# One-hots of the targets in the count loop: from VectorE to GpSimd

## The diff under test

The target one-hots are made on GpSimd, with one operation for each group of 128 edges instead of one operation for the four groups of a block. GpSimd waits for the slots (`made`) once, and for the matmuls of block j-2 before block j. TensorE waits for each group's target one-hot instead of the block's.

```diff
@@ pool_program
             for u in range(2):
                 pool.memset(Sh[u][:, :, N:NW], 1.0).then_inc(*p.up())
+            pool.wait_ge(*made.at(2))
+            for j in range(NB):
+                if j >= 2:
+                    pool.wait_ge(*mm.at(3 * (j - 1)))
+                for c in range(CH):
+                    pool.tensor_scalar(Dh[j % 2][:, c, :], g.iota_tp[:], order[:, 1, j * CH + c:j * CH + c + 1], None,
+                                       ALU.is_equal).then_inc(*target_hot.up())
             pool.wait_ge(*padded.at(16))
             pool.wait_ge(*taken.at(1))
             store_records(g, 0, EARLY)
@@ pe_counts
             u = j % 2
-            pe.wait_ge(*target_hot.at(j + 1))
             for w, (a, b) in enumerate(SPANS):
                 if j:
                     pe.wait_ge(*kept.at(3 * (j - 1) + w + 1))
                 for c in range(CH):
                     if w == 0:
+                        pe.wait_ge(*target_hot.at(CH * j + c + 1))
                         pe.wait_ge(*one.at(CH * j + c + 1))
@@ dve_onehots
             if j >= 2:
                 dve.wait_ge(*mm.at(3 * (j - 1)))
-            dve.tensor_tensor(Dh[u][:], g.iota_tp[:, None, :].to_broadcast([128, CH, TP]),
-                              order[:, 1, j * CH:(j + 1) * CH, None].to_broadcast([128, CH, TP]),
-                              ALU.is_equal).then_inc(*target_hot.up())
             for c in range(CH):
                 dve.tensor_scalar(Sh[u][:, c, 0:N], g.iota[:], order[:, 0, j * CH + c:j * CH + c + 1], None,
                                   ALU.is_equal).then_inc(*one.up())
```

## The computation

```python
edge_index = jnp.stack([src, dst])
deg = jnp.maximum(jax.ops.segment_sum(jnp.ones(dst.shape, jnp.float32), dst, num_segments=1250), 1.0)
x = x + _L0_gnn_ref(_layernorm(x, axis=-1), edge_index, L0_gnn_W, L0_gnn_b)
```

## The kernel as it stood

| | |
|---|---|
| time, median of 3 | 2846.57 us (2839.11 to 2853.45) |
| profiled execution | 2855.35 us, span 2853.6 us |
| busy over the span | PE 84%, DVE 55%, ACT 29%, POOL 21% |
| 140 to 240 us, inside the count loop | DVE 99.00 us, PE 96.88 us, ACT 55.35 us, POOL 0.14 us; granted clock of TensorE 1.00 |
| count loop | matmuls of L441 from 148.7 to 265.8 us |

### Profiler output for the unedited kernel

How to read it: one execution, slowest core, us unless ns; L and a number is a source line. 1 busy time by engine, 2 the same in 40 slices (tenths; PEclk the granted TensorE clock), 3 DMA queues, 4 the chain that set the end, 5 groups by cost and what they waited for, 6 DMA issues and landing times. The chain is left out here.

```text
span 2853.6 us, 31028 instructions
## 1 busy us (share of the span) xinstructions
PE 2397.5 (84%) x10569; PEld 1522.1 (53%) x10569; DVE 1581.5 (55%) x3576; ACT 829.6 (29%) x1868; POOL 613.0 (21%) x661
## 2 busy tenths in 40 slices
PE   3899957999964887885587999999999889959886
PEld 1356437999953666663453455444554434435443
DVE  9999554333443766676226999546983363531100
ACT  0156001111112766672112466114650200011110
POOL 0000533565303555540111000000000101012212
PEclk9999978999986988997598999999999899979998
DMA  5000555888834666661534554213531531359995
GB/s 138 1 1 20 156 159 168 285 280 261 284 85 134 194 177 184 176 168 45 180 117 170 194 170 155 91 64 119 190 117 44 186 132 54 133 189 373 381 364 195
DMA packets 169900, 466.00 MB, mean 163 GB/s; under 512 B 26365, under 2 KB 59117, under 8 KB 163888
## 3 DMA queue, kind: packets, MB, share of 16 engines
q1 hardware_dynamic: 124880, 357.25, 36.6%
q0 software_dynamic: 37808, 94.23, 12.4%
q10 hardware_dynamic: 7056, 12.55, 1.2%
HBM read 407.29 MB, written 56.44 MB: 163 GB/s over the span
## 5 line engine op out<-in xcount | busy, mean ns | idle before, releaser
L2306 PE MATMUL psum<-x_res,HH 125*128 125x512 f32 (+1 forms) x960 | 348.3, 522 | 10.6 <-DVE x_res L2510 10.0
L2306 PEld LDWEIGHTS psum<-x_res,HH 125*128 125x128 f32 x960 | 180.4, 191 | 168.1 <-issue 144.4
L849 POOL DMA_INDIRECT recd<-edge_records,edge_slots x160 | 193.4, 1209 | 246.6 <-issue 215.2
L1811 ACT ACTIVATE hg<-hg,ex 128x129 f32<-128x129 f32 x784 | 235.1, 389 | 1.6
L1645 POOL DMA_INDIRECT hg<-HT,srcidx x196 | 189.6, 967 | 133.6 <-POOLq L80 70.9
L1769 PE MATMUL psum<-hg,Dh 128*125 128x258 f32 x784 | 208.0, 424 | 10.1 <-issue 8.0
L2296 PE MATMUL psum<-W,XO 128*125 128x512 f32 x480 | 208.8, 596 | 0.0
L1769 PEld LDWEIGHTS psum<-hg,Dh 128*125 128x125 f32 x784 | 160.7, 211 | 42.7 <-issue 12.2
L1247 PE MATMUL psum<-xgT,w 128*128 128x187 f32 x1024 | 170.5, 325 | 4.0 <-issue 2.1
L1679 DVE CUSTOM_DVE_ANT_0 junk<-mb,psum 125x512 f32<-125x512 bf16 x196 | 123.1, 683 | 87.1 <-remote 75.4
L1247 PEld LDWEIGHTS psum<-xgT,w 128*128 128x128 f32 x1024 | 163.7, 192 | 8.6 <-issue 5.6
(11 more groups left out here) (568 smaller groups left out, 3971.2 us busy)
## 6 DMA issues: line engine op xcount, KB each, us to landing
w<-in_L_ffn_w SPq DMA_DIRECT2D x64, 1024.0 KB
wd<-in_L_ffn_W_down SPq DMA_DIRECT2D x24, 2560.0 KB
MK<-CT SPq DMA_DIRECT2D x80, 625.0 KB
wu<-in_L_ffn_W_up SPq DMA_DIRECT2D x8, 2730.0 KB
wd_ahead<-in_L_ffn_W_down SPq DMA_DIRECT2D x6, 2560.0 KB
rows<-ROWS POOLq DMA_DIRECT2D x24, 625.0 KB, 7.0
DH<-hot ACTq DMA_DIRECT2D x49, 250.0 KB
Dh<-DH SPq DMA_DIRECT2D x49, 250.0 KB
```

What stands on the lines that cost most here:

```text
L849: g.nc.gpsimd.indirect_dma_start(out=g.recd, out_offset=bass.IndirectOffsetOnAxis(ap=g.posi[:, c:c + 1], axis=0), in_=g.E8[:, c, :], in_of ...
L1811: ins = act.activation(heads[:, h, :], heads[:, h, :], ACT.Copy, scale=ex[j % 2][:, c, h:h + 1])
L2306: return pe.matmul(flat[:, at:at + x1 - x0], HH[:, k, h * DH + c * 128:h * DH + c * 128 + 128], z[n % 4][:, x0:x1], start=(k == 0 and i < ...
```

## Expected

VectorE was to keep bounding the count loop: 1.82 + 4 x 0.2 = 2.62 us a pass against 2.41 us, +0.21 us x 49 = +10 us, all on the path, giving 2856 us, range 2833 to 2880 us.

## On the chip

New time over old: 1.0163, so slower.

The kernel takes 2897.69 us (median of 10 runs, 2882.08 to 2904.21) against 2848.82 us before in the same comparison: a ratio of 1.0163, 95% interval 1.0139 to 1.0187. It is 49 us slower. The profiled span grew from 2853.6 to 2893.7 us, by 40.1 us.

A forecast was written before the change was run, and what follows sets the result against it.

The forecast's parts named there:

- what could be gained: Count loop: with target one-hots off VectorE and no conflict, a gain of about 0.3 us x 49 = 15 us.
- VectorE's rest: Count loop: VectorE keeps four source one-hots, 1.82 us a pass, once the target one-hot's 0.59 us is gone.
- TensorE's limit: Count loop: with only 1.82 us left on VectorE, the loop falls back on TensorE at about 2.1 us a pass.
- the two engines get in each other's way: Kernel start: VectorE's scalar comparisons beside GpSimd took 226 ns shortest, 316 median, one 1253; so GpSimd operations hold VectorE up.
- GpSimd's own work is no limit: Count loop: a 128x128 cast took 0.28 us, so GpSimd's four 128x125 operations need about 1.2 us a pass.
- who waits for whom: Count loop: each GpSimd operation holds up VectorE's source one-hots by 0.1 to 0.28 us, likeliest 0.2 us.
- the conflict: Count loop: four holds of 0.2 us lengthen VectorE's pass from 1.82 to 2.62 us, 2.2 to 2.95 at the ends.

## Review

### Why the prediction was wrong

The prediction said 2856 us, within 2833 to 2880 us; the kernel takes 2897.69 us. A pass below is one block of the count loop: four source one-hots, the target one-hots and 12 matmuls. GpSimd's operations are counted by the time from one start to the next.

**The main cause.** GpSimd now sets the pace of the count loop, and VectorE's source one-hots hold it up. A pass of the loop went from 2.41 to 3.27 us. GpSimd's four comparisons need 4 x 0.577 = 2.31 us with VectorE silent, and 3.27 us beside VectorE's source one-hots: 0.96 us of waiting. Over 49 passes the wait is 0.96 x 49 = 47 us, and the rest is (2.31 - 2.41) x 49 = -5 us, together 42 us against the 41.1 us by which the loop grew. Two runs show that the wait comes from VectorE's source one-hots. With VectorE's source one-hots left out from the third block on, a pass took 2.31 us and the kernel 0.9981 of before. With VectorE just as often at work, but reading 392 columns of PSUM instead of 1250 of SBUF, it took 2.30 us and the kernel 0.9986 of before, where the change has 1.0163.

**Right: what could be gained.** The prediction put VectorE's rest at 1.82 us and TensorE's limit at 2.1 us a pass, a gain of 15 us if GpSimd's part were free. With GpSimd's operations left out from the third block on a pass took 2.12 us and the kernel 12 us less than before (0.9939, interval 0.9918 to 0.9959). The prediction gave no row for the 2.1 us, so that it came so close was in part luck.

**Right in kind: the two engines get in each other's way.** The prediction read this from VectorE's comparisons at the start of the kernel, one of which took 1253 ns beside an iota of GpSimd. The Trainium skill states it in "SBUF — State Buffer", section "Who interferes with whom": VectorE in a fast mode that uses two ports and GpSimd share a pair of ports, and whichever comes second waits. The runs agree that the two hold each other up, and that a VectorE reading PSUM doesn't: GpSimd's comparison then stayed at 592 to 598 ns. No run shows VectorE's mode or its ports. The section also says that the one that comes first keeps the pair for its whole instruction. For comparisons of 0.577 us that doesn't fit: two of them run through VectorE's four source one-hots in a pass, and the four together take only 0.16 to 0.24 us longer.

**The step that failed first: "GpSimd's own work is no limit".** The prediction priced the comparison by a cast, 0.28 us, and four by 1.2 us a pass. With VectorE silent the comparisons start 0.577 us apart, so four take 2.31 us. That is already more than TensorE's 2.12 us. Reading the value for each partition is 0.09 us of one (0.49 us with a constant). With 64 columns in place of 125 they started 0.41 us apart, so by these two points a column costs 2.7 ns beside some 0.24 us of fixed time.

**The step that failed with it: who waits for whom.** The prediction charged the conflict to VectorE alone, 0.8 us a pass, and nothing to GpSimd. It is nearly the other way round. VectorE's four source one-hots take 2.07 to 2.15 us in a pass of the changed kernel against 1.91 us with GpSimd's comparisons left out, so they lose about 0.2 us, and VectorE then waits for TensorE for 0.88 to 1.44 us. GpSimd loses 0.96 us: its comparisons grow from 593 ns to between 816 and 1104 ns while VectorE is at work. The prediction had read the conflict from one place at the start of the kernel before. There GpSimd's iota of 1254 ns began at 4.66 us and VectorE's short comparison just after it:

```profile
L507 DVE TENSOR_SCALAR CT<-dstf x1: 1253/1253/1253, 4.8 to 4.8; 125x160 f32<-125x160 f32 x1
```

That place shows VectorE losing to a GpSimd operation already under way, and nothing of what GpSimd loses to a VectorE that is always at work.

**It takes both errors together.** With the comparison replaced by a cast and everything else as in the change, three of four casts waited too (535 to 543 ns, where the first of a block took 293 ns), yet the four took 1.75 us, a pass 2.11 us. With the comparison's own length but no conflict a pass took 2.30 us, still under the 2.41 us of before. Only the long operation and the wait together make 3.27 us.

**Open.** The comparison is lengthened by up to about 0.5 us, the cast only by 0.24 us. The runs don't say why, but there is a pattern: the waiting casts started 0.48 to 0.49 us apart, one to each source one-hot, while the comparisons that lie wholly beside source one-hots started 1.04 to 1.09 us apart, one to every two (in this row of the changed kernel, VectorE's four run from 164.26 to 166.41 us).

```profile
L418 POOL TENSOR_SCALAR Dh<-iota_tp,order x2: 1058/1080/1101, 164.4 to 165.5; 128x125 bf16<-128x125 f32 x2
```

Whether a comparison waits twice was not tested. Open too is which part of VectorE's operation does the harm, its source in SBUF, the f16 type or its 1250 columns, since the run with PSUM changed all three.

### What to carry to other kernels

Before work moves to an idle engine, price it by the same operation on that engine, not by one of the same shape: on GpSimd a comparison took 593 ns and a cast 293 ns. Then write the pass as a sum for each engine, and charge a conflict to each of the two in turn; here the engine with the least slack lost the most. A gain of 12 us stood against a loss of 49 us here, since four operations at 0.577 us left only 0.1 us for any wait in a pass of 2.41 us. About 1 us of those four is the fixed part, paid four times. One operation over all four groups, as VectorE had it, would by the same two numbers take 0.24 + 500 x 0.0027 = 1.6 us; that is an estimate far beyond the widths measured, and no run tried it.

### What the runs showed of the hardware

- GpSimd's comparison of 128x125 f32 with a value for each partition, to bf16: 593 ns, 0.577 us from one to the next; with a constant 528 ns and 0.49 us; at 64 columns 446 ns and 0.41 us. A cast of 128x125 took 293 ns at its shortest.
- Beside VectorE's 1250-column comparisons from f16 in SBUF (0.45 us apart alone) three of four casts of GpSimd took 535 to 543 ns and its comparison up to 1104 ns; VectorE's fell back only to about 0.5 us apart.
- A cast that started 0.03 us after such a VectorE comparison took 293 to 295 ns, and the VectorE comparison 662 to 664 ns in place of 561 to 569 ns.
- Beside VectorE's 392-column comparisons from PSUM, which kept VectorE busy 97% of the time (38.77 of 40 us), GpSimd's comparison stayed at 592 to 598 ns.
